# Feed-forward stages in units of two tiles, with the four-bit rounding by a bf16 magnitude

## The edit

Two tiles form a unit: product, maximum, scale, inverse, both GpSimd multiplications, silu, the copy after the transposes and the addition to `x` each act on two tiles (128 x 704) at once, and gate, up and down use pairs of PSUM banks. PSUM is one tensor now, so that an instruction can span two banks; gate and up have one pair of banks each, where they had two banks in turn. The rounding has nine steps and no bitwise and: ScalarE writes the magnitude, scaled by 2^22, as bf16, and two VectorE operations each take its maximum with a constant and add, or subtract, the result. The order on the engines changes with it: statistics of the next sequence are taken at the end of the second unit of a sequence, and the first four rounding steps of that sequence stand at the head of the next unit, ahead of its product. The transposes of the input use bank 0 instead of bank 7. The attention's buffers now start where those of the tiles do. The attention and expert stages ahead of a feed-forward stage run the nine steps for its first sequence.

```diff
-        bank = [psum(f"bank{i}", [P, 512]) for i in range(8)]
+        banks = psum("bank", [P, 8, 512])
+        bank = [banks[:, i, :] for i in range(8)]
...
+        UW = 2
+        f_x, f_xv = carve(S), carve(S)
+        f_xa = carve(S // 2).bitcast(BF16)
+        at_attn1 = at
+        f_sg = [carve(UW * F) for _ in range(2)]
+        f_h = [carve(UW * F) for _ in range(2)]
+        f_v = [carve(UW * F) for _ in range(2)]
+        f_q = [carve(UW * FT * P).rearrange("p (w k) -> p w k", w=UW) for _ in range(2)]
         f_xT = [carve(S), sb("f_xT1", [P, S])[:, :]]
-        f_qT = [carve(FT * P).rearrange("p (c t) -> p c t", c=FT) for _ in range(2)]
+        f_qT = [carve(UW * FT * P).rearrange("p (w c t) -> p w c t", w=UW, c=FT) for _ in range(2)]
+        f_a = carve(UW * F // 2).bitcast(BF16)
+        at = at_attn1
         a_q = [carve(S) for _ in range(2)]
...
+        XSTEPS = 9
+        X_ACT = 5
+        NUDGE = 1.0 + 2.0 ** -21
+
+        def grid_steps(y, val, mag, q, mx, nsc, nud, inv):
+
+            width = 1
+            for n in y.shape[1:]:
+                width *= n
+            blocks = width // BLK
+            yb, vb = (t.rearrange("p (b k) -> p b k", k=BLK) for t in (y, val))
+            over = lambda t: t[:, 0:blocks].rearrange("p (b a) -> p b a", a=1).broadcast_to([P, blocks, BLK])
+            if len(q.shape) == 3:
+                w = q.shape[1]
+                q_out = q.rearrange("p w (b k) -> p w b k", k=BLK)
+                q_in = val.rearrange("p (w b k) -> p w b k", w=w, k=BLK)
+                q_over = nsc[:, 0:blocks].rearrange("p (w b a) -> p w b a", w=w, a=1).broadcast_to([P, w, blocks // w, BLK])
+            else:
+                q_out, q_in, q_over = q.rearrange("p (b k) -> p b k", k=BLK), vb, over(nsc)
+            return [
+                lambda: nc.vector.tensor_reduce(mx[:, 0:blocks], yb, AX, ALU.max, apply_absolute_value=True),
+                lambda: nc.vector.tensor_scalar(nsc[:, 0:blocks], mx[:, 0:blocks], -1.0 / 6.0, -1e-12, ALU.mult, ALU.min),
+                lambda: nc.vector.tensor_scalar(nud[:, 0:blocks], mx[:, 0:blocks], NUDGE / 6.0, NUDGE * 1e-12, ALU.mult, ALU.max),
+                lambda: nc.vector.reciprocal(inv[:, 0:blocks], nud[:, 0:blocks]),
+                lambda: nc.gpsimd.tensor_tensor(vb, yb, over(inv), ALU.mult),
+                lambda: nc.scalar.activation(mag, val, ACT.Abs, scale=2.0 ** 22),
+                lambda: nc.vector.scalar_tensor_tensor(val, mag, MAGIC, val, ALU.max, ALU.add),
+                lambda: nc.vector.scalar_tensor_tensor(val, mag, MAGIC, val, ALU.max, ALU.subtract),
+                lambda: nc.gpsimd.tensor_tensor(q_out, q_in, q_over, ALU.mult),
+            ]
...
-        JF = 2 * TPB
-        LAG = 3
+        UPB = TPB // UW
+        JF = 2 * UPB
+        CHAIN = 9
+
+        def chain_at(T, u, k):
+
+            return T.at(CHAIN * JF // 2, u // 2 * CHAIN + k)
+
+        def pair(i):
+            return banks[:, i:i + UW, 0:F]
+
...
+        def h_steps(u):
+            b = u % 2
+            product = lambda: nc.vector.tensor_tensor(units(f_h[b]), pair(2), units(f_sg[b]), ALU.mult)
+            return [product] + grid_steps(f_h[b], f_v[b], f_a, f_q[b][:, :, 0:F], bmax[b], bscale[b], bnudged[b], binv[b])
...
+                for u in range(JF + 3 if last else JF):
+                    n, t = u // UPB + 1, u % UPB
+                    follows = u < JF and not (last and n == 2)
+                    if last and u == UPB + 1:
+                        next_stats(dve, name, s, T, s["acc"], Turn(0, 2, base).of(UPB, 1))
+                    if last and u == UPB + 2:
                         next_norm_vector(dve, name, s, T)
                     if follows and t == 0:
                         x_step(T, n, 0)
+                        x_step(T, n, 1)
                         x_step(T, n, 2)
+                        x_step(T, n, 3)
                     if follows and t == 1:
+                        x_step(T, n, 6)
+                    if u < JF:
+                        product(T, u, first, last)
+                    if follows and t == 1:
+                        x_step(T, n, 7)
+                    if u < JF:
+                        h_step(T, u, 1, first)
+                    if active(u - 1, JF, first, last):
+                        h_step(T, u - 1, 7, first)
+                    if u < JF:
+                        h_step(T, u, 2, first)
+                        h_step(T, u, 3, first)
+                        h_step(T, u, 4, first)
+                    if active(u - 1, JF, first, last):
+                        h_step(T, u - 1, 8, first)
+                    if active(u - 3, JF, first, last):
+                        add_out(T, u - 3)
+                    if not last and t == UPB - 1:
+                        ln_stats(dve, s, T, n + 1, F_LINKS)
...
+                for u in range(JF + 1 if last else JF):
+                    n, t = u // UPB + 1, u % UPB
+                    follows = u < JF and not (last and n == 2)
                     if follows and t == 0:
                         x_part(T, n, 4)
                     if follows and t == 1:
+                        x_part(T, n, 8)
+                    if u < JF:
+                        h_part(T, u, 5, first)
+                    if active(u - 1, JF, first, last):
+                        h_part(T, u - 1, 9, first)
+                    if not last and t == UPB - 1:
+                        ln_rstd(pool, s, T, n + 1, shifted=True)
+                    if last and u == UPB + 1:
+                        next_rstd(pool, name, s, T)
...
+            def magnitude_h(T, u, first):
+                act.wait_ge(s[f"hc{u % 2}"], chain_at(T, u, X_ACT + 1))
+                if u >= 1 or not first:
+                    act.wait_ge(s[f"hc{(u - 1) % 2}"], chain_at(T, u - 1, CHAIN))
+                h_steps(u)[X_ACT + 1]().then_inc(s[f"hc{u % 2}"], 1)
...
+                for u in range(JF + 2 if last else JF):
+                    n, t = u // UPB + 1, u % UPB
+                    follows = u < JF and not (last and n == 2)
+                    if u < JF:
+                        silu(T, u, first)
+                    if active(u - 1, JF, first, last):
+                        magnitude_h(T, u - 1, first)
+                    if follows and t == 0:
+                        magnitude_x(T, n)
+                    if active(u - 2, JF, first, last):
+                        copy_h(T, u - 2, first)
+                    if follows and t == UPB - 1:
                         copy_x(T, n)
+                    if not last and t == UPB - 1:
                         ln_norm_scalar(act, s, T, n + 1)
+                    if last and u == UPB + 2:
                         next_norm_scalar(act, name, s, T)
...
+            def gate_up(T, u, first):
+                if u % UPB == 0:
+                    pe.wait_ge(s["xT"], T.of(1, u // UPB, 1))
+                xt = [f_xT[u // UPB][:, (u % UPB * UW + w) * P:(u % UPB * UW + w + 1) * P] for w in range(UW)]
+                if u >= 1 or not first:
+                    pe.wait_ge(s["sg"], T.at(JF, u))
+                for w in range(UW):
+                    last = nc.tensor.matmul(bank[w][:, 0:F], xt[w], fgT[:, :], start=True, stop=True)
+                last.then_inc(s["g"], 1)
+                if u >= 1 or not first:
+                    pe.wait_ge(s[f"hc{(u - 1) % 2}"], chain_at(T, u - 1, 1))
+                for w in range(UW):
+                    last = nc.tensor.matmul(bank[2 + w][:, 0:F], xt[w], fuT[:, :], start=True, stop=True)
+                last.then_inc(s["u"], 1)
+
...
+                for u in range(JF + 3 if last else JF):
+                    n, t = u // UPB + 1, u % UPB
+                    follows = u < JF and not (last and n == 2)
+                    if u < JF:
+                        gate_up(T, u, first)
+                    if active(u - 2, JF, first, last):
+                        transpose_h(T, u - 2)
+                    if follows and t == UPB - 1:
+                        transpose_x(T, n, T.at(JF, u + 1))
+                    if active(u - 3, JF, first, last):
+                        down(T, u - 3)
...
```

More of the change, by code:

```diff
@@ L443, in next_quantise @@
                     if k:
-                        eng.wait_ge(s2["xq"], T2.of(QSTEPS, 0, k))
+                        eng.wait_ge(s2["xq"], T2.of(XSTEPS, 0, k))
                     else:
@@ L559, in body @@
                         next_norm_vector(dve, name, s, T)
-                    if last and g in (CH + 8, CH + 10, CH + 12):
-                        next_quantise(dve, name, {CH + 8: (0, 1, 2, 3), CH + 10: (5,), CH + 12: (7, 8)}[g])
+                    if last and g in (CH + 8, CH + 12):
+                        next_quantise(dve, name, {CH + 8: (0, 1, 2, 3), CH + 12: (6, 7)}[g])
                     for n, o in ((1, 0), (2, CH)):
@@ L613, in body @@
                     next_rstd(pool, name, s, T)
-                    next_quantise(pool, name, (4, 9))
```

(166 more changed lines are left out.)

19 lines of the change are left out of this document (removed).

## The program it belongs to

```python
_GRID = [0.0, 0.5, 1.0, 1.5, 2.0, 3.0, 4.0, 6.0]
_MID = [0.25, 0.75, 1.25, 1.75, 2.5, 3.5, 5.0]
def fp4_quant_dequant(x):              # blocks of 16 along the last dim
    xb = x.reshape(shape[:-1] + (shape[-1] // 16, 16))
    scale = jnp.maximum(jnp.max(jnp.abs(xb), axis=-1, keepdims=True) / 6.0, 1e-12)
    xn = xb / scale
    idx = jnp.searchsorted(_MID, jnp.abs(xn))
    return (_GRID[idx] * jnp.sign(xn) * scale).reshape(shape)
def fp4_linear(x, w):
    return jnp.einsum('bsk,nk->bsn', fp4_quant_dequant(x), fp4_quant_dequant(w))
h = silu(fp4_linear(x, w_gate)) * fp4_linear(x, w_up)      # 128 -> 352
out = fp4_linear(h, w_down)                                # 352 -> 128
x = x + 0.5 * out
```

## Baseline

| | before |
|---|---|
| time, median of 3 runs (lowest, highest) | 1482.12 us (1481.2, 1484.28) |
| the profiled execution's own time | 1483.81 us |
| its span | 1482.1 us |
| busy: PE, DVE, ACT, POOL | 1290.3, 978.9, 727.0, 305.9 us |
| mean granted TensorE clock | 0.947 |
| first and last start of a down matmul (line 1389) | 1083.5 and 1471.9 us |

### Its profile

The page is one execution under the profiler, slowest core; times in us unless marked ns, Lnnn a source line. Parts: engine busy times, 40 slices in busy tenths (PEclk is TensorE's granted clock), DMA queues, the critical chain, the costliest instruction groups (busy, mean ns, idle before and its releaser), DMA issues. The chain is left out here.

```text
span 1482.1 us, 22429 instructions
## 1 busy us (share of the span) xinstructions
PE 1290.3 (87%) x5818; PEld 768.3 (52%) x5818; DVE 978.9 (66%) x3054; ACT 727.0 (49%) x1913; POOL 305.9 (21%) x407
## 2 busy tenths in 40 slices
PE   4999998899999999999999699999857668876674
PEld 3666665454545454555544366666534445544443
DVE  4566665566666666666665456665599976669995
ACT  3444443366565656666666344444444434344442
POOL 1000001111121112111111100000166641126663
PEclk8999999799999999999999899999989889988897
DMA  7222221000000000000000122222000000000001
GB/s 220 79 79 80 78 83 32 1 1 1 1 1 1 1 2 0 1 0 1 1 1 1 36 72 80 80 77 84 32 0 1 1 0 1 0 1 1 1 0 57
DMA packets 32407, 44.11 MB, mean 30 GB/s; under 512 B 3944, under 2 KB 14384, under 8 KB 32304
## 3 DMA queue, kind: packets, MB, share of 16 engines
q1 hardware_dynamic: 32304, 42.97, 9.5%
HBM read 40.60 MB, written 2.36 MB: 29 GB/s over the span
## 5 line engine op out<-in xcount | busy, mean ns | idle before, releaser
L995 DVE CUSTOM_DVE_ANT_0 bank<-bank,mask_kq 128x512 f32<-128x512 f32 (+3 forms) x512 | 236.2, 523 | 189.8 <-PE bank L870 189.8
L1096 ACT ACTIVATE arena<-bank,nmax 128x512 f32<-128x512 f32 (+3 forms) x512 | 264.4, 530 | 192.8 <-DVE nmax L995 192.8
L646 ACT ACTIVATE hbuf<-tbuf 128x512 f32<-128x512 f32 x256 | 161.2, 632 | 250.5 <-DVE tbuf L544 246.9
L544 DVE SCALAR_TENSOR_TENSOR tbuf<-bank,wb 128x512 f32<-128x512 f32 x256 | 175.2, 690 | 158.9 <-PE bank L750 143.5
L757 PE MATMUL bank<-hbuf,downT 128*128 128x512 f32 x512 | 263.3, 597 | 11.2 <-ACT hbuf L646 11.2
L748 PE MATMUL bank<-yT_hi,upT_hi 128*128 128x512 f32 x256 | 184.6, 721 | 0.6 <-DVEq L321 0.6
L870 PE MATMUL bank<-q,k 64*128 64x512 f32 (+3 forms) x1024 | 175.7, 462 | 4.9 <-DVE k L987 3.1
L1153 POOL TENSOR_TENSOR vscaled<-arena,rinv 128x512 f32<-128x512 f32 x64 | 66.9, 1045 | 458.9 <-DVE rinv L1000 458.9
L879 PE MATMUL bank<-arena,vscaled 128*64 128x512 f32 (+3 forms) x1024 | 152.0, 439 | 0.0
L870 PEld LDWEIGHTS bank<-q,k 64*128 64x128 f32 x1024 | 90.5, 188 | 89.6 <-issue 44.0
L1389 PE MATMUL bank<-fdT,arena 128*128 128x128 f32 x384 | 69.9, 326 | 68.2 <-ACT arena L1328 68.0
(11 more groups left out here) (167 smaller groups left out, 2218.7 us busy)
## 6 DMA issues: line engine op xcount, KB each, us to landing
wb<-w_scratch SPq DMA_DIRECT2D x128, 256.0 KB, 3.1
out_dram<-x_res SPq DMA_DIRECT2D x1, 2048.0 KB, 8.7
arena<-in_L_attn_W_qkv_dram SPq DMA_DIRECT2D x3, 512.0 KB, 8.9
arena<-in_L_ffn_w_down_dram SPq DMA_DIRECT2D x1, 1024.0 KB, 8.9
arena<-in_L_attn_W_o_dram SPq DMA_DIRECT2D x1, 512.0 KB, 6.9
x_res<-in_L_attn_x_dram SPq DMA_DIRECT2D x1, 256.0 KB, 2.7
w_scratch<-wT SPq DMA_DIRECT2D x16, 16.0 KB, 1.4
arena<-in_L_ffn_w_down_dram SPq DMA_DIRECT2D x1, 176.0 KB, 2.7
```

The source lines that it names most:

```text
L544: nc.vector.scalar_tensor_tensor(tbuf[g % 3][:, :], bank[g % 3][:, :], 0.0, wb[g // CPE % WBR][:, :], ALU.max, ALU.mult).then_inc(s["t"], 1)
L646: nc.scalar.activation(hbuf[g % 3][:, :], tbuf[g % 3][:, :], ACT.Square).then_inc(s["h"], 1)
L995: nc.vector.tensor_tensor_reduce(bank[c % 4][:, 0:w], bank[c % 4][:, 0:w], mask_kq[:, 0:w], -1.0, FAR, ALU.add, ALU.min, nmax[g % 2][:, m: ...
L1096: nc.scalar.activation(prob[g % 2][:, h, ROWS[kt]:ROWS[kt + 1]], bank[c % 4][:, 0:S - kt * P], ACT.Exp, scale=-1.0, bias=nmax[g % 2][:, m: ...
```

## Timing with the edit

Change in run time: +0.77%.

The changed kernel took 1492.93 us (median of 5 runs, 1492.1 to 1497.16) against 1481.97 us before: ratio 1.0077, 95% interval 1.006 to 1.0095. It is slower by 11 us.

The account below looks back on a forecast made before the run. VectorE bounds the feed-forward stages; 12 us work plus 5.3 and 0.5 us waits give about 17.8 us a sequence against 18.15, some 5 us over fourteen. Stage-end gains and fill and drain about cancel: 1475 us, 8 in 10 between 1453 and 1497.

Parts of the forecast that it names:

- the normalised rows: Feed-forward sequence: VectorE stands still for GpSimd's wide multiplications, inverse deviation and ScalarE's normalisation, 5 to 5.5 us, taken as 5.3.
- the down matmuls: Feed-forward sequence: a wait for these matmuls, now behind the input's transposes, may add 0.5 us.
- the 1 to 1.5 us of GpSimd's wide multiplications: After the next sequence's statistics: the part of two multiplications, 1.6 to 2.0 us each, still to run before the inverse deviation.
- the work left on VectorE: Feed-forward sequence: about 12 us of VectorE work remain from some 16.5 us after the savings.
- the start, 16.5 us: Kernel before: VectorE works some 16.5 us of the 18.15 us that one sequence of four tiles takes.
- The removal of the bitwise and: Rounding on VectorE: saves 0.744 us a tile and the input's 0.58 us, 3.6 us a sequence.
- Wider instructions: Feed-forward tiles: halving the number of VectorE's other tile instructions saves about 1 us more a sequence, an estimate.
- The prediction's sentence on a slower ending: Feed-forward stages: wide GpSimd operations and lower-clocked TensorE stretch a sequence to 18.8 us, about 1491 us; chance of slower 0.29.

## Review

### Why the prediction was wrong

The forecast was 1475 us, a gain of 7; the kernel lost 11 and took 1492.9 us.

**The main cause of the loss is where the wide units' order puts the next sequence's statistics.** They stand at the end of a sequence's last unit, and the first step of the next unit needs what follows from them: GpSimd's inverse deviation (2.2 us from start to end), and ScalarE's normalisation (1.65 us). VectorE stood idle for 61.5 us in 14 sequences. With the statistics taken one unit earlier, and GpSimd's inverse deviation with them, that wait was 16.4 us and the kernel took 1452.5 us, 40 us less. In the kernel before, with the old rounding and single tiles, the same late place cost 46 us (1481.2 to 1527.2, one run). So the loss is in the order. Whether it also goes when the statistics stay late and the first steps on the next input stand behind the product was not tried.

**The waiting was forecast about right, but as a sum.** The prediction said 5.3 us for the normalised rows and 0.5 us for the down matmuls in each sequence, 5.8 together. VectorE was idle 6.0 us a sequence: 4.4 for the rows and 1.5 for the down matmuls. Two errors of about 1 us cancel, which is luck. The rows came sooner because the 1 to 1.5 us of GpSimd's wide multiplications that were to be still running were not: the second one ended as VectorE ended the statistics (1119.06 and 1119.07 us).

**The step that failed is the work left on VectorE.** It was put at 12 us a sequence and measured 13.88; 13.88 + 6.00 is the 19.88 us that a sequence took, not 17.8. Over 14 sequences that is 29 us more than forecast, of which the rest of the kernel, 7.7 us shorter, took a part back. 0.3 us of the miss lies in the start, 16.5 us where four whole sequences show 16.79; the rest is that the term was mis-sized twice:

- The removal of the bitwise and was to save 3.6 us a sequence, its mean of 0.744 us for each of four tiles and the input's 0.58. With the rounding alone changed, at single tiles, VectorE's busy time fell by 2.74 us a sequence (16.79 to 14.05). A sequence took 2.02 us less (18.27 to 16.25) and the kernel 34.6. The mean was not the and's own work: the shortest took 0.331 us, and the longer ones had stood still behind GpSimd and were shown as busy. That block did not go on in the addition and subtraction, which kept their means (521 and 615 ns before, 523 and 601 after). But neighbouring instructions of VectorE overlap in the trace, so busy time falls by less than the duration of what is removed; and 0.72 us came back as idle time, most of it a new wait for GpSimd.
- Wider instructions were to save another 1 us, a term taken from no row. They saved 0.2 (14.05 to 13.88). The longer GpSimd operations (1.4 to 1.9 us instead of 0.8 to 1.2) block the additions and subtractions of two SBUF inputs: the addition on 128 x 512 took 1.6 us in the wide units and 0.63 us in single tiles, the subtraction 1.07 and 0.68. That is 1.36 us a sequence, more than the saving that was expected. Fewer neighbours overlap, too: the durations of all of VectorE's instructions add up to about 16.9 us a sequence in single tiles and 15.5 in wide units, 1.4 less, but they overlap by about 2.8 us there and 1.6 here.

The Trainium skill has the rule for the additions on its page "SBUF — State Buffer", section "Who interferes with whom": a VectorE instruction with two SBUF inputs shares a read interface with a GpSimd instruction that reads SBUF, and whichever starts second is blocked for all of the other's time. The trace agrees: the blocked additions on 128 x 512 end 0.55 us after GpSimd's operation, whatever their own start. The and has one SBUF input, so this sentence does not cover it; that it was blocked rests on the trace, where the longer ones on 128 x 352 end 0.20 us after GpSimd's operation.

**The prediction's sentence on a slower ending came near the time, 1491 us, by a part of the cause.** It had wide GpSimd operations and a low TensorE clock stretch a sequence to 18.8 us. GpSimd's operations do stretch it, and the granted clock fell from 0.88 to 0.78. But a sequence took 19.88 us, and the time came out so near only because the rest of the kernel was 7.7 us shorter. Nor does the clock explain the loss alone: with the statistics early it was still 0.80 and the kernel 40 us faster.

**What the units themselves are worth:** with the wait mostly gone they took 1452.5 us, single tiles with the same rounding 1446.6 us. The rounding gives the gain of this change, the units none that a run showed. How the remaining 6 us divide between the 16.4 us that are left of the wait, the waits for TensorE at the lower clock (0.80, and 0.98 with single tiles) and the blocks by GpSimd was not tried.

**A single block removed gained nothing here.** With the 128 x 512 addition of the changed kernel moved to where GpSimd idles, its mean fell from 1.6 to 0.68 us, but the kernel took 1495.0 us. Other instructions stood still in its place: in one of five sequences the subtraction behind it (1.83 us), in the others a small operation on the maxima (1.04 us instead of 0.18).

### What to carry to other kernels

When tiles are merged into wider units, count how many units lie between a producer and its consumer on the in-order engines: the same chain over GpSimd and ScalarE was hidden behind a tile's work before and bare after, and its place was worth 40 to 46 us, more than all that the rounding saved. Before an instruction's mean is booked as a saving, compare it with its shortest time; what lies between the two may be a wait for another engine, which can come back as idle time or in another instruction. Try the parts of a double change apart: the rounding alone was 2.3% faster, and with the units and their order it was 0.8% slower.

### What the runs showed of the hardware

An operation on VectorE that is blocked by GpSimd is shown as busy, not idle: the same 128 x 512 addition at 0.63 and 1.6 us, the and on 128 x 352 at 0.33 and 1.18 us. An operation with one SBUF input can be blocked as well: the one on the maxima (128 x 44) took 1.04 us instead of 0.18, and ended 0.04 us after GpSimd's. The block works the other way too: GpSimd's multiplication of 128 x 704 by the scale took 1.83 us where a VectorE addition of two SBUF inputs ran 0.59 us into it, and 1.38 us where VectorE ran no such operation beside it. A maximum over 704 elements (0.88 us) and a product with an input in PSUM (0.87 us) kept their times beside GpSimd.
